# First attention of a two-layer decoder: the second score blocks from three products of high and low parts

## The chip, the cores and the metric

The kernel runs on one core of a Trainium2 chip. Its engines are TensorE (PE: matmuls, with weight loads shown as PEld), VectorE (DVE), ScalarE (ACT), GpSimd (POOL) and SyncE (SP, which issues DMAs). The metric is the device time of one execution in microseconds (us); lower is better.

## The reference

Two decoder layers over `x` of 4 batches, 256 tokens, 256 channels in float32. Each layer is an attention, a graph-like or cross block and a mixture of experts, each followed by a residual and a layer norm. The change touches the first attention alone:

```python
B_, T_, _ = query.shape                     # 4, 256, 256; 16 heads of 128
q = (query @ w_q + b_q).reshape(B_, T_, NUM_HEADS, HEAD_SIZE)
k = (query @ w_k + b_k).reshape(B_, T_, NUM_HEADS, HEAD_SIZE)
v = (query @ w_v + b_v).reshape(B_, T_, NUM_HEADS, HEAD_SIZE)
logits = jnp.einsum('bthd,bThd->bhtT', q, k) * jax.lax.rsqrt(jnp.float32(HEAD_SIZE))
logits = logits - 10000000000.0 * (1.0 - mask)          # causal
weights = jax.nn.softmax(logits, axis=-1)
attn = jnp.einsum('bhtT,bThd->bthd', weights, v).reshape(B_, T_, NUM_HEADS * HEAD_SIZE)
out = attn @ w_o + b_o
```

The reference goes on with a top-k similarity between context rows, masked experts with a top-1 router, a second attention with rotary positions, a cross attention and 16 experts.

## The kernel before

`attention(c, layer, weights)` writes both attentions; `rope` is true for the second. The first works in 16 steps (`PAIRS_OF_HEADS`): steps 0 to 7 take two heads each of batches 0 and 1, steps 8 to 15 the same heads of batches 2 and 3. `STEPS = 2` steps share a group of four heads' weights. All five engines have a program of their own, written out by hand in one block, and each takes its instructions strictly in the order written; semaphores join them.

Values that need more than one pass of rounding are kept as a high part (`_hi`, float32r) and a low part (`_lo`, the rest). `mm3` (L121) makes a product of two such values from three matmuls: high by high (L126), high by low (L127), low by high (L128). The projections, values and output products are made so. The scores are not: they are plain float32 matmuls of `queries` and `keys`, which TensorE shows as two rows each.

**A step on TensorE** (from one block of scores to the next) goes: `scores(s + 1)`; three of the four projection units of step s + 2 (`k0`, `k1`, `q0`: six 128x512 matmuls each); two banks of transposed probabilities of step s; the fourth unit `q1`; the third bank of transposes; `pv(s)`. Every odd s adds four value tiles and two output tiles. A step without these is called short below, one with them long; a short and a long one are a pair. Steps 0 to 13 hold projections, so there are seven pairs of them.

`scores(s)` fills banks 0 to 2: the first query block of each of four (head, batch) units against 128 keys (L767, 128x128), then the second against 256 keys (L773, 128x256).

**Banks.** Projections, `pv`, values and outputs share banks 5 to 7 as a ring of three (`RING`, `claim`): unit n may be written only when VectorE has counted unit n - 3 as emptied (`s_taken`). Banks 3 and 4 take the transposes and are emptied by ScalarE (`pt`, L903).

**VectorE's order in a step:** `peaks(s + 1)` (L1005, mask and row minimum of the negated scores, which ScalarE's exponentials wait for); then for each of the four units `proj` (L987 or L989: add the bias, scale the queries, write 128x512), each followed by two operations of a search for the 76th largest similarity (`threshold`: L1043, L1048, L1050), which has nothing to do with the attention; then two more of these, `inverses(s + 1)` (L1013), `pv(s)` (L1025, the low part of the attended values, which frees their banks), and in a long step the copies of the value tiles (L994) and two additions of outputs (L1032).

**ScalarE's order in a step:** `exps(s + 1)` (L897, eight exponentials), `pt(s)` (L903, three copies of transposes), `pv(s)` (L914, high parts), `norm(s + 1)` (L925).

Of the kernel before, what the change touches and what calls it, by code (L numbers as in the profile page):

```python
# [5 lines left out]
F32R = mybir.dt.float32r  # L6
# [5 lines left out]
P = 128  # L12
# [489 lines left out]
def attention(c, layer, weights):  # L502
# [36 lines left out]
    with ExitStack() as ctx:  # L539
        sb = lambda name, shape, dt=F32: ctx.enter_context(nc.sbuf_tensor(f"a{layer}_{name}", shape, dt))  # L540
        queries, keys = sb("queries", [DH, 2, HALF]), sb("keys", [DH, min(KH, 2), HALF])
# [46 lines left out]
        with nc.Block() as block:  # L588
# [123 lines left out]
            def _(pe):  # L712
# [42 lines left out]
                def scores(s):  # L755
# [8 lines left out]
                    for b in range(B):  # L764
                        j, row = b // 2, b % 2 * T
                        i, at, width = scores_bank(b, 0)
                        last = nc.tensor.matmul(c.banks[i][:, at:at + width], queries[:, j, row:row + P], keys[:, j % keys.shape[1], row:row + width], start=True, stop=True)  # L767
                    last.then_inc(s_scores, 1)
                    for b in range(B):
                        j, row = b // 2, b % 2 * T  # L770
                        i, at, width = scores_bank(b, 1)
                        out = c.banks[i][:, at:at + width]
                        last = nc.tensor.matmul(out, queries[:, j, row + P:row + T], keys[:, j % keys.shape[1], row:row + width], start=True, stop=True)  # L773
                        if at + width == BANK:
                            last.then_inc(s_scores, 1)
# [113 lines left out]
            def _(act):  # L889
                def exps(s):  # L890
# [55 lines left out]
                first_values(range(0, early))  # L946
                exps(0)
                first_values(range(early, NT // 2))
                norm(0)
                for s in range(LAST + 1):  # L950
                    late = s == LAST - 1 or rope and s % STEPS
                    if s < LAST and not late:
                        exps(s + 1)
                    pt(s)
# [11 lines left out]
            def _(dve):  # L966
                def proj(s, u):
# [15 lines left out]
                    else:  # L983
                        head = head_of(s, j) + (0 if what == "q" else HEADS)
                        bias = c.bias_t[:, head:head + 1]
                        if what == "q":
                            last = nc.vector.tensor_scalar(queries[:, j], bank[:], bias, SCALE, ALU.add, ALU.mult)  # L987
                        else:
                            last = nc.vector.tensor_scalar(keys[:, j], bank[:], bias, None, ALU.add)  # L989
# [6 lines left out]
                def peaks(s):  # L996

                    for i in range(3):
# [4 lines left out]
                        for r in range(rows):  # L1003
                            part = c.banks[i][:, r * width:(r + 1) * width]
                            last = nc.vector.tensor_tensor_reduce(part, part, mask, -1.0, 3e38, ALU.add, ALU.min, neg_peak[:, n + r:n + r + 1])  # L1005
# [981 lines left out]
```

## Time and profile before

| | |
|---|---|
| time, median of 3 runs | 898.83 us (893.0 to 900.52) |
| the profiled execution's own time | 897.82 us |
| its span | 896.0 us |
| TensorE busy | 801.3 us, 89% of the span |
| VectorE busy | 576.4 us, 64% |
| ScalarE busy | 424.8 us, 47% |
| GpSimd busy | 499.4 us, 56% |
| mean granted TensorE clock | 0.957 |
| first attention, from its first to its last block of scores | 28.9 to 299.6 us |

Busy time of TensorE includes the pipelined tail of every matmul, so that matmuls that overlap read as one busy stretch; how fast work is issued is read from the starts of rows. A row of a timeline merges instructions of one kind that follow each other: it gives the start, the time from the first start to the last end, and the count (`x8`). What stands in brackets is idle time of the engine just before, and who ended it.

### The profile page before, as it was taken

The numbers are of one execution on the slowest core, as the hardware profiler recorded it, in microseconds if no ns is written. First come the engines' busy times: TensorE is split into PE (matmuls) and PEld (weight loads), VectorE is DVE, ScalarE is ACT, GpSimd is POOL, SyncE is SP. The second block draws the span as 40 slices with busy tenths as digits, with TensorE's granted clock in tenths as the row PEclk, the third lists the DMA queues.
The fourth block names the chain that finished last, engine by engine and source line by source line (L and its number), as shares of the span: only waits on it lengthen the run. The fifth ranks groups of instructions, "written<-read, shape, count | busy, mean of one in ns | idle before, by whom it ended". The sixth has DMA issues, their size and how long they took to land. (4 is left out here: it accounts for less than half of the span.)

```text
span 896.0 us, 14554 instructions
## 1 busy us (share of the span) xinstructions
PE 801.3 (89%) x4727; PEld 686.7 (77%) x4733; DVE 576.4 (64%) x1659; ACT 424.8 (47%) x1193; POOL 499.4 (56%) x409
## 2 busy tenths in 40 slices
PE   7899999999999876693899999998986699999995
PEld 5678888888888765492688888888874488888885
DVE  4796967868768576126677767776737655555555
ACT  5264635636546554260376575666653433232232
POOL 4757277657587351514446555555412367777764
PEclk9999999999999996896999999999999699999998
DMA  6220711212415112553010111011001011111111
GB/s 201 72 94 1 236 45 50 95 43 99 137 36 182 48 54 68 193 119 84 30 53 1 53 53 54 6 49 54 24 1 37 12 35 53 35 53 53 35 41 48
DMA packets 58331, 59.09 MB, mean 66 GB/s; under 512 B 5392, under 2 KB 49312, under 8 KB 58272
## 3 DMA queue, kind: packets, MB, share of 16 engines
q1 hardware_dynamic: 57504, 56.24, 20.3%
q0 software_dynamic: 768, 2.10, 0.7%
q8 instruction: 32, 0.52, 0.2%
q14 instruction: 27, 0.22, 0.1%
HBM read 50.00 MB, written 8.32 MB: 65 GB/s over the span
## 5 line engine op out<-in xcount | busy, mean ns | idle before, releaser
L897 ACT ACTIVATE a_probs<-bank,a_neg_peak 128x128 f32<-128x128 f32 (+1 forms) x256 | 103.2, 429 | 89.2 <-DVE a_neg_peak L1005 89.2
L925 ACT ACTIVATE a_probs<-a_probs,a_row_inv 128x128 f32<-128x128 f32 (+1 forms) x256 | 92.0, 448 | 20.0 <-DVE a_row_inv L1013 20.0
L1005 DVE CUSTOM_DVE_ANT_0 bank<-bank,causal 128x128 f32<-128x128 f32 (+1 forms) x256 | 82.2, 392 | 15.8 <-PE bank L767 15.8
L903 ACT ACTIVATE a_probs_t<-bank 128x512 f32<-128x512 f32 x96 | 53.9, 596 | 74.6 <-PE bank L787 74.5
L126 PE MATMUL bank<-a_wo_hi,a_ot_hi 128*128 128x256 f32 x256 | 74.7, 292 | 7.5 <-DVE a_ot_lo L1025 7.5
L1713 POOL TENSOR_TENSOR d_h_lo<-d_h,d_h_hi 128x512 fp32r<-128x512 f32 x40 | 51.7, 1294 | 53.1 <-ACT d_h_hi L1832 39.6
L406 POOL TENSOR_TENSOR a_wk_hi<-raw_k,one 128x512 fp32r<-128x512 f32 (+1 forms) x24 | 21.6, 902 | 100.8 <-DMA raw_k<-in_L_attn_w_k_dram 61.8
L806 PE MATMUL bank<-a_probs_t,a_vals 128*128 128x256 f32 x256 | 76.4, 380 | 0.0
L1918 DVE TENSOR_TENSOR d_h<-d_silu,bank 128x512 f32<-128x512 f32 x40 | 27.5, 688 | 73.2 <-PE bank L128 73.0
L127 PE MATMUL bank<-a_wo_lo,a_ot_hi 128*128 128x256 f32 x256 | 73.3, 286 | 0.0
L128 PE MATMUL bank<-a_wo_hi,a_ot_lo 128*128 128x256 f32 x256 | 73.2, 286 | 0.0
L1925 DVE SCALAR_TENSOR_TENSOR x<-bank,d_gate,x 128x256 f32<-128x256 f32 x160 | 64.5, 476 | 2.4 <-PE bank L128 0.2
L128 PE MATMUL bank<-xt_hi,d_w_lo 128*128 128x512 f32 x160 | 63.9, 400 | 0.0
L127 PE MATMUL bank<-xt_lo,d_w_hi 128*128 128x512 f32 x160 | 63.9, 399 | 0.0
L126 PE MATMUL bank<-xt_hi,d_w_hi 128*128 128x512 f32 x160 | 63.9, 399 | 0.0
L148 PE MATMUL bank<-idle 128*128 128x512 bf16 x94 | 31.3, 504 | 33.6 <-DMA sim<-y_sorted,b_place 12.4
L773 PE MATMUL bank<-a_keys,a_queries 128*128 128x256 f32 x256 | 60.6, 379 | 0.0
L787 PE MATMUL bank<-ident,a_probs 128*128 128x128 f32 x384 | 53.4, 275 | 6.1 <-ACT a_probs_t L903 6.1
L787 PEld LDWEIGHTS bank<-ident,a_probs 128*128 128x128 f32 x384 | 44.3, 141 | 16.5 <-ACT a_probs_t L903 10.8
L634 POOL TENSOR_TENSOR a_queries<-sim 128x512 f32<-128x512 f32 x32 | 40.7, 1279 | 27.7 <-DVE sim L980 27.7
L980 DVE TENSOR_TENSOR sim<-bank,a_sin 64x512 f32<-64x512 f32 x80 | 55.1, 688 | 1.1
L897 ACT ACTIVATION_READ_ACCUMULATOR a_probs<-bank,a_neg_peak 128x1 f32 x256 | 55.3, 216 | 0.0
(314 smaller groups left out, 2427.6 us busy)
## 6 DMA issues: line engine op xcount, KB each, us to landing
d_raw<-in_L_ffn_we_dram SPq DMA_DIRECT2D x48, 128.0 KB, 2.2
raw_k<-in_L_attn_w_k_dram SPq DMA_DIRECT2D x8, 512.0 KB, 6.5
raw_q<-in_L_attn_w_q_dram SPq DMA_DIRECT2D x8, 512.0 KB, 5.6
raw_v<-in_L_attn_w_v_dram SPq DMA_DIRECT2D x8, 512.0 KB, 7.7
raw_o<-in_L_attn_w_o_dram SPq DMA_DIRECT2D x8, 512.0 KB, 3.6
kv<-_L_ffn_expert_masks_dram SPq DMA_DIRECT2D x16, 256.0 KB, 3.0
kvt<-_L_ffn_expert_masks_dram SPq DMA_DIRECT2D x16, 256.0 KB, 3.4
raw_q<-in_L_attn_Wq_dram SPq DMA_DIRECT2D x8, 512.0 KB, 4.7
```

The source lines that it names most:

```text
L126: nc.tensor.matmul(out, l_hi, r_hi, start=start, stop=False)
L127: nc.tensor.matmul(out, l_hi, r_lo, start=False, stop=False)
L128: return nc.tensor.matmul(out, l_lo, r_hi, start=False, stop=stop)
L773: last = nc.tensor.matmul(out, queries[:, j, row + P:row + T], keys[:, j % keys.shape[1], row:row + width], start=True, stop=True)
L787: last = nc.tensor.transpose(c.banks[3 + turned % 2][:, slot % 4 * P:(slot % 4 + 1) * P], probs[s % 2][:, i, at:at + P], c.ident[:])
L806: nc.tensor.matmul(out, vals_of(s)[:, 2 * i, cols], probs_t[:, at:at + T], start=True, stop=False)
L897: nc.scalar.activation(probs[s % 2][:, i, at:at + width], c.banks[i][:, at:at + width], ACT.Exp, bias=neg_peak[:, n:n + 1], scale=-1.0, ac ...
L903: nc.scalar.activation(probs_t[:, i * BANK:(i + 1) * BANK], c.banks[3 + (3 * s + i) % 2][:], ACT.Copy).then_inc(s_pt_free, 1)
L925: last = nc.scalar.activation(part, part, ACT.Copy, scale=row_inv[:, s % 2, n + r:n + r + 1])
L980: last = nc.vector.tensor_tensor(two(across[to:to + HALF_BLOCK, n % 2]), two(bank[at:at + HALF_BLOCK]), many(sin[at:at + HALF_BLOCK], HALF ...
L1005: last = nc.vector.tensor_tensor_reduce(part, part, mask, -1.0, 3e38, ALU.add, ALU.min, neg_peak[:, n + r:n + r + 1])
L1925: last = nc.vector.scalar_tensor_tensor(c.x[:, t], c.banks[4 + u][:, (t % 2) * D:(t % 2 + 1) * D], g, c.x[:, t], ALU.mult, ALU.add, accum_ ...
```

## The change

In the first attention only, the second score blocks (128 queries by 256 keys) are made by `mm3` instead of one float32 matmul each. For that ScalarE gets a new routine `high(s)`, which writes for each unit of step s the high part with the bias added: all 512 columns of the keys (`keys_hi`), and for the queries only the second block of each batch (`late_hi`, 256 columns). VectorE's `proj` waits for that part (`s_high`), and writes two things for each unit: the float32 part that the first score block still needs (256 columns of `queries` or `keys`), and the low part (`keys_lo` 512 columns, `late_lo` 256). It counts the bank as emptied after the second. The factor `SCALE` moves from the queries to the operation that negates the scores, at no instruction. The first score blocks stay float32 matmuls of the same size. The second attention (`rope`) keeps its code.

```diff
+            queries, keys = sb("queries", [DH, 2, 2, P]), sb("keys", [DH, 2, 2, P])
+            late_hi, late_lo = sb("late_hi", [DH, 2, 2, P], F32R), sb("late_lo", [DH, 2, 2, P], F32R)
+            keys_hi, keys_lo = sb("keys_hi", [DH, 2, HALF], F32R), sb("keys_lo", [DH, 2, HALF], F32R)
+            s_high = c.sem(f"a{layer}_high")
...
-                        last = nc.tensor.matmul(c.banks[i][:, at:at + width], queries[:, j, row:row + P], keys[:, j % keys.shape[1], row:row + width], start=True, stop=True)
+                        l, r = (queries[:, j, row:row + P], keys[:, j % keys.shape[1], row:row + width]) if rope else (queries[:, j, b % 2], keys[:, j, b % 2])
+                        last = nc.tensor.matmul(c.banks[i][:, at:at + width], l, r, start=True, stop=True)
...
-                        last = nc.tensor.matmul(out, queries[:, j, row + P:row + T], keys[:, j % keys.shape[1], row:row + width], start=True, stop=True)
+                        if rope:
+                            last = nc.tensor.matmul(out, queries[:, j, row + P:row + T], keys[:, j % keys.shape[1], row:row + width], start=True, stop=True)
+                        else:
+                            span = slice(row, row + width)
+                            last = mm3(nc, out, late_hi[:, j, b % 2], late_lo[:, j, b % 2], keys_hi[:, j, span], keys_lo[:, j, span], True, True)
...
+                def high(s):
+
+                    for u, (what, j) in enumerate(units(s) if s <= LAST and not rope else ()):
+                        act.wait_ge(s_proj, PROJ_BEFORE[s] + u + 1)
+                        head = head_of(s, j) + (0 if what == "q" else HEADS)
+                        bank = ring_bank("proj", s, u)
+                        if what == "q":
+                            last = nc.scalar.activation(late_hi[:, j], bank[:].rearrange("p (b i t) -> p b i t", b=2, i=2)[:, :, 1], ACT.Identity, bias=c.bias_t[:, head:head + 1])
+                        else:
+                            last = nc.scalar.activation(keys_hi[:, j], bank[:], ACT.Identity, bias=c.bias_t[:, head:head + 1])
+                        last.then_inc(s_high, 1)
...
+                high(0)
                 exps(0)
+                high(1)
                 first_values(range(early, NT // 2))
                 norm(0)
                 for s in range(LAST + 1):
                     late = s == LAST - 1 or rope and s % STEPS
                     if s < LAST and not late:
                         exps(s + 1)
+                    high(s + 2)
                     pt(s)
...
+                        rows = bank[:].rearrange("p (b i t) -> p b i t", b=2, i=2)
+                        dve.wait_ge(s_high, n + 1)
+                        nc.vector.tensor_scalar((queries if what == "q" else keys)[:, j], rows[:, :, 0], bias, None, ALU.add)
                         if what == "q":
-                            last = nc.vector.tensor_scalar(queries[:, j], bank[:], bias, SCALE, ALU.add, ALU.mult)
+                            last = nc.vector.scalar_tensor_tensor(late_lo[:, j], rows[:, :, 1], bias, f32(late_hi[:, j]), ALU.add, ALU.subtract)
                         else:
-                            last = nc.vector.tensor_scalar(keys[:, j], bank[:], bias, None, ALU.add)
+                            last = nc.vector.scalar_tensor_tensor(keys_lo[:, j], bank[:], bias, f32(keys_hi[:, j]), ALU.add, ALU.subtract)
                         last.then_inc(s_taken, 1)
...
-                            last = nc.vector.tensor_tensor_reduce(part, part, mask, -1.0, 3e38, ALU.add, ALU.min, neg_peak[:, n + r:n + r + 1])
+                            last = nc.vector.tensor_tensor_reduce(part, part, mask, -1.0 if rope else -SCALE, 3e38, ALU.add, ALU.min, neg_peak[:, n + r:n + r + 1])
```

ScalarE's rows of one step in the middle of the first attention, before: the exponentials, the copies of transposes, the high parts of the attended values, the normalisation.

```order
L897 ACTIVATE a_probs,a_row_sum<-bank,a_neg_peak 128x128 x4
L897 ACTIVATE a_probs,a_row_sum<-bank,a_neg_peak 128x256 x4
L903 ACTIVATE a_probs_t<-bank 128x512 x3
L914 ACTIVATE a_ot_hi<-bank,bias_t 128x512 x2
L925 ACTIVATE a_probs<-a_probs,a_row_inv 128x128 x4
L925 ACTIVATE a_probs<-a_probs,a_row_inv 128x256 x4
```

The same step of the change (line numbers are those of the changed kernel).

```order
L921 ACTIVATE a_probs,a_row_sum<-bank,a_neg_peak 128x128 x4
L921 ACTIVATE a_probs,a_row_sum<-bank,a_neg_peak 128x256 x4
L911 ACTIVATE a_keys_hi<-bank,bias_t 128x512 x2
L909 ACTIVATE a_late_hi<-bank,bias_t 128x256 x2
L927 ACTIVATE a_probs_t<-bank 128x512 x3
L938 ACTIVATE a_ot_hi<-bank,bias_t 128x512 x2
L949 ACTIVATE a_probs<-a_probs,a_row_inv 128x128 x4
L949 ACTIVATE a_probs<-a_probs,a_row_inv 128x256 x4
```

Four activations now stand behind all eight exponentials and ahead of all three copies of transposes.

VectorE's rows of the last two units of a step and what follows them, before: bias of `q1`, the search, the inverses, the low parts of the attended values.

```order
L987 TENSOR_SCALAR a_queries<-bank,bias_t 128x512
L1048 MAX a_top<-a_work 128x8
L1050 MATCH_REPLACE a_work<-a_top,a_work 128x256
L1048 MAX a_top<-a_work 128x8
L1050 MATCH_REPLACE a_work<-a_top,a_work 128x256
L1013 RECIPROCAL a_row_inv<-a_row_sum 128x4
L1013 RECIPROCAL a_row_inv<-a_row_sum 128x2 x2
L1025 SCALAR_TENSOR_TENSOR a_ot_lo<-bank,bias_t,a_ot_hi 128x512 x2
```

The same place of the change.

```order
L1015 TENSOR_SCALAR a_queries<-bank,bias_t 128x256
L1017 SCALAR_TENSOR_TENSOR a_late_lo<-bank,bias_t,a_late_hi 128x256
L1078 MAX a_top<-a_work 128x8
L1080 MATCH_REPLACE a_work<-a_top,a_work 128x256
L1078 MAX a_top<-a_work 128x8
L1080 MATCH_REPLACE a_work<-a_top,a_work 128x256
L1043 RECIPROCAL a_row_inv<-a_row_sum 128x4
L1043 RECIPROCAL a_row_inv<-a_row_sum 128x2 x2
L1055 SCALAR_TENSOR_TENSOR a_ot_lo<-bank,bias_t,a_ot_hi 128x512 x2
```

Each unit has one operation more, both of which wait for ScalarE; the search stands behind each pair as it stood behind each single one.

TensorE's block of scores, before, with the first rows of the projection behind it.

```order
L767 MATMUL bank<-a_keys,a_queries 128x128 x4
L773 MATMUL bank<-a_keys,a_queries 128x256 x4
L126 MATMUL bank<-xt_hi,a_wk_hi 128x512
L127 MATMUL bank<-xt_lo,a_wk_hi 128x512
L128 MATMUL bank<-xt_hi,a_wk_lo 128x512
```

The same block of the change, its first two units.

```order
L775 MATMUL bank<-a_keys,a_queries 128x128 x4
L126 MATMUL bank<-a_keys_hi,a_late_hi 128x256
L127 MATMUL bank<-a_keys_lo,a_late_hi 128x256
L128 MATMUL bank<-a_keys_hi,a_late_lo 128x256
L126 MATMUL bank<-a_keys_hi,a_late_hi 128x256
L127 MATMUL bank<-a_keys_lo,a_late_hi 128x256
L128 MATMUL bank<-a_keys_hi,a_late_lo 128x256
```

Four float32 matmuls of 256 columns have become twelve products of the same width; their order among the other blocks is as it was.

## Rows read from the trace of the kernel before

**Rows 1.** The page: its head, the span of the profiled execution.

```profile
span 896.0 us, 14554 instructions
```

**Rows 2.** Windows (us, busy time and count by engine, granted clock, DMA): short, long step.

```profile
228.35:240.49 12.14, 12.14 (x71) 10.55 (x69) 10.53 (x35) 5.69 (x20) 7.64 (x4) 1.00 0.27 83
240.49:263.99 23.50, 23.50 (x143) 20.81 (x142) 16.33 (x52) 12.47 (x38) 14.53 (x11) 1.00 0.26 92
```

**Rows 3.** TensorE's waits, 60.9 to 299.6 us, the largest: total, times, longest.

```profile
PE bank L126 <- DVE a_ot_lo L1025: 0.8, 1, 0.8
```

**Rows 4.** Timeline (start, duration, engine, line) of TensorE: output products, then a short step.

```profile
222.61 0.28 PE L126 MATMUL bank<-a_wo_hi,a_ot_hi 128*128 128x256 f32 x1
...
228.35 1.05 PE L767 MATMUL bank<-a_keys,a_queries 128*128 128x128 f32 x8
229.25 1.89 PE L773 MATMUL bank<-a_keys,a_queries 128*128 128x256 f32 x8
...
231.21 0.39 PE L127 MATMUL bank<-xt_lo,a_wk_hi 128*128 128x512 f32 x1
...
235.17 1.03 PE L787 MATMUL bank<-ident,a_probs 128*128 128x128 f32 x8
...
237.43 0.60 PE L787 MATMUL bank<-ident,a_probs 128*128 128x128 f32 x4
```

**Rows 5.** Timeline of VectorE, short then long step: peaks, first unit, low parts.

```profile
229.45 0.30 DVE L1005 CUSTOM_DVE_ANT_0 bank<-bank,causal 128x128 f32<-128x128 f32 x1 [0.20 <-PE bank L767]
...
232.57 0.75 DVE L989 TENSOR_SCALAR a_keys<-bank,bias_t 128x512 f32<-128x512 f32 x1 [0.49 <-PE bank L128]
...
241.19 1.39 DVE L1025 SCALAR_TENSOR_TENSOR a_ot_lo<-bank,bias_t,a_ot_hi 128x512 fp32r<-128x512 f32 x2
...
242.50 0.28 DVE L1005 CUSTOM_DVE_ANT_0 bank<-bank,causal 128x128 f32<-128x128 f32 x1
...
244.98 0.74 DVE L989 TENSOR_SCALAR a_keys<-bank,bias_t 128x512 f32<-128x512 f32 x1
...
252.86 1.45 DVE L1025 SCALAR_TENSOR_TENSOR a_ot_lo<-bank,bias_t,a_ot_hi 128x512 fp32r<-128x512 f32 x2
```

**Rows 6.** Timeline of TensorE in that long step: the second value tile begins.

```profile
254.04 0.40 PE L126 MATMUL bank<-a_wv_hi,xt_hi 128*128 128x512 f32 x1
```

**Rows 7.** Timeline of ScalarE: exponentials of the short step, first and last; of the long, first.

```profile
230.58 0.37 ACT L897 ACTIVATE a_probs<-bank,a_neg_peak 128x128 f32<-128x128 f32 x1 [9.92 <-DVE a_neg_peak L1005]
...
233.67 0.24 ACT L897 ACTIVATION_READ_ACCUMULATOR a_probs<-bank,a_neg_peak 128x1 f32 x1
...
244.04 0.35 ACT L897 ACTIVATE a_probs<-bank,a_neg_peak 128x128 f32<-128x128 f32 x1
```

**Rows 8.** Groups by form (count, then busy us and mean ns) nearest to the new operations.

```profile
L903 ACT ACTIVATE a_probs_t<-bank 128x512 f32<-128x512 f32 x96 | 53.9, 596 | 74.6 <-PE bank L787 74.5
...
L914 ACT ACTIVATE a_ot_hi<-bank,bias_t 128x512 fp32r<-128x512 f32 x32 | 21.9, 690 | 20.1 <-PE bank L807 20.1
...
L1025 DVE SCALAR_TENSOR_TENSOR a_ot_lo<-bank,bias_t,a_ot_hi 128x512 fp32r<-128x512 f32 x32 | 22.6, 738 | 5.6 <-ACT a_ot_hi L914 5.6
...
L1925 DVE SCALAR_TENSOR_TENSOR x<-bank,d_gate,x 128x256 f32<-128x256 f32 x160 | 64.5, 476 | 2.4 <-PE bank L128 0.2
```

**Rows 9.** Timeline of step 0: VectorE's peaks, ScalarE's first exponential, TensorE's third transposes.

```profile
50.81 0.28 DVE L1005 CUSTOM_DVE_ANT_0 bank<-bank,causal 128x128 f32<-128x128 f32 x1
...
53.60 0.34 ACT L897 ACTIVATE a_probs<-bank,a_neg_peak 128x128 f32<-128x128 f32 x1
...
57.42 0.66 PE L787 MATMUL bank<-ident,a_probs 128*128 128x128 f32 x4 [1.63 <-ACT a_probs_t L903]
```

**Rows 10.** Windows as in rows 2, around two waits of TensorE and behind the first.

```profile
36.90:40.40 3.50, 1.59 (x8) 1.01 (x7) 3.33 (x6) 0.00 (x0) 3.42 (x4) 1.00 0.00 0
40.40:43.80 3.40, 3.40 (x10) 2.62 (x9) 2.64 (x8) 0.60 (x1) 2.10 (x2) 0.50 0.01 2
54.00:57.40 3.40, 1.80 (x10) 1.18 (x8) 3.18 (x6) 3.40 (x17) 1.46 (x1) 1.00 0.19 51
```

More of the change, by code:

```diff
@@ L540, in attention @@
         sb = lambda name, shape, dt=F32: ctx.enter_context(nc.sbuf_tensor(f"a{layer}_{name}", shape, dt))
-        queries, keys = sb("queries", [DH, 2, HALF]), sb("keys", [DH, min(KH, 2), HALF])
+        if rope:
+            queries, keys = sb("queries", [DH, 2, HALF]), sb("keys", [DH, min(KH, 2), HALF])
+        else:
[3 more added lines that the diff above has]
+            s_high = c.sem(f"a{layer}_high")
         vals = [sb(f"vals{i}", [P, NT // 2, GROUP * DH]) for i in range(2 if rope else 1)]
@@ L772, in scores @@
                         out = c.banks[i][:, at:at + width]
-                        last = nc.tensor.matmul(out, queries[:, j, row + P:row + T], keys[:, j % keys.shape[1], row:row + width], start=True, stop=True)
+                        if rope:
+                            last = nc.tensor.matmul(out, queries[:, j, row + P:row + T], keys[:, j % keys.shape[1], row:row + width], start=True, stop=True)
+                        else:
+                            span = slice(row, row + width)
+                            last = mm3(nc, out, late_hi[:, j, b % 2], late_lo[:, j, b % 2], keys_hi[:, j, span], keys_lo[:, j, span], True, True)
                         if at + width == BANK:
@@ L889, in _ @@
             def _(act):
+                def high(s):
[5 more added lines that the diff above has]
+                            last = nc.scalar.activation(late_hi[:, j], bank[:].rearrange("p (b i t) -> p b i t", b=2, i=2)[:, :, 1], ACT.Identity, bias=c.bias_t[:, head:head + 1])
+                        else:
+                            last = nc.scalar.activation(keys_hi[:, j], bank[:], ACT.Identity, bias=c.bias_t[:, head:head + 1])
+                        last.then_inc(s_high, 1)
                 def exps(s):
```

## The prediction

> **What bounds the kernel now.** I read the windows first. In a short step of the first attention TensorE is busy 12.14 of 12.14 us at a granted clock of 1.00 (its 2.4 GHz level), in a long one 23.50 of 23.50, ScalarE about half of that, VectorE 10.53 of 12.14 in the short one [rows 2]. Busy time of TensorE holds pipeline tails, so I read its waits next: in thirteen steps its largest total is one wait of 0.8 us [rows 3]. So these steps run at the pace at which TensorE issues, and a pair lasts 35.6 us (228.35 to 263.99) [rows 2].
>
> The reader should then see how close VectorE is behind. In the short step its peaks begin 1.10 us after the scores (228.35, 229.45), in the long one 2.01 us after (240.49, 242.50) [rows 2, 4, 5]: it has lost 0.9 us, because a step without values and outputs gives it more work than TensorE takes time. It loses more in the long step's first half, and regains it while TensorE makes values and outputs. The nearest point comes just before. The second value tile needs the bank that VectorE frees with the first of the two L1025: freed at 252.86 + 0.74 = 253.60, used at 254.04 [rows 5, 6, 8]. **VectorE has 0.44 us to lose in a pair; the rest becomes a wait of TensorE.**
>
> **The change, part by part.**
>
> *TensorE.* 48 products of 256 columns take 222.61 to 228.35, 0.12 us each [rows 4]. The second score block in float32 begins at 229.25; the projection behind it has its second matmul at 231.21 and the block of transposes 17 matmuls later at 235.17, so 0.233 us a matmul and the block ends at 230.98: 1.73 us [rows 4]. Twelve products are 1.44 us. The change removes 0.29 us per block, 4.6 us over 16, if nothing else waits.
>
> *VectorE's operations.* A 128x512 operation from PSUM with bias is 0.74 us, a 128x256 one 0.476, and two L1025 in a row take 1.39 or 1.45 instead of 1.48: an operation beside another overlaps by 0.03 to 0.09 [rows 5, 8]. A key unit keeps its 0.74 and gets a 128x256, +0.40 with the larger overlap, which I take, +0.48 without. A query unit swaps 0.74 for two of 0.476, +0.14 with the same overlap, +0.21 without. Two of each per step: 1.08 us, at most 1.38. A pair costs **2.2 us** (bounds 1.9 and 2.8).
>
> *ScalarE's operations.* `keys_hi` is the form of L914, 0.69 us; `late_hi`, half as wide, lies between that and the 0.35 of a 128x128 exponential with a bias; I take 0.49 [rows 7, 8]. Together 2.4 us per step, on an engine with room for them [rows 2]. What they cost is their place in the queue, not their sum.
>
> *The new wait on VectorE.* `proj` of `k0` now needs `keys_hi`, which ScalarE makes only after all eight exponentials. Behind that wait on VectorE stand the other three units, ten search operations, the inverses, the low parts, the next peaks.
> - Short step: exponentials begin 1.13 us after the peaks began (229.45, 230.58) and last 3.33 (to 233.91) [rows 5, 7]. Add 0.69 for `keys_hi`: VectorE starts `k0` 5.17 us after its peaks began; before it was 3.12 (232.57) [rows 5]. It loses **2.05 us**.
> - Long step: exponentials begin 1.54 us after the peaks (242.50, 244.04), since ScalarE's normalisation is just ahead; plus 3.33 and 0.69, and 0.03 to hand over, 5.59, before 2.48 (244.98) [rows 5, 7]. It loses **3.1 us**.
>
> *What that makes of a pair.* VectorE frees the bank of the second value tile 2.2 + 2.05 + 3.1 = 7.35 us later, less the 0.44 it had, plus about 0.1 for the hand-over: TensorE starts that tile **7.0 us** later. The time saved in the score blocks does not help: the tile waits for VectorE whenever TensorE comes. After it VectorE has room again: at the start of the short step it stood idle 0.20 us until the scores came [rows 5], so each pair begins with nothing owed.
>
> *TensorE's other waits lie inside these 7.0 us.* `pt` now stands behind the high part of `q1`, which TensorE projects only after the second bank of transposes. Before, the third bank followed `q1` at once (237.43) [rows 4]. Now it waits for 0.2 of hand-over (as `k0` waits from the end of its matmuls, 231.21 - 0.23 + 1.40 = 232.38, to 232.57), 0.49 of `late_hi` and 0.60 of one `pt` [rows 4, 5, 8]: 1.3 us per step, 1.0 net of the score block. The long step starts with VectorE 4.1 us behind (2.01 plus 2.05 plus 1.08, less the 1.0 by which the scores come later). There `q1` needs the bank of `k0`, freed at 4.1 + 5.6 + 1.1 = 10.8 us after the scores; its turn comes at 6.82 + 0.87 - 0.29 = 7.4 (0.87 is the eight transposes, from 235.17 to where `q1`'s six matmuls of 0.233 must begin to end at 237.43) [rows 4]. So a wait of about 3.4 us, then 1.3 us for `pt`. `pv` then ends near 16.6 us, and the second value tile could follow at 18; VectorE frees its bank only at about 19.4. These waits are covered.
>
> *The first pair* is worse. In step 0 exponentials begin 2.79 us after the peaks (50.81, 53.60) [rows 9], so `k0` starts at 2.79 + 3.33 + 0.69 + 0.03 = 6.8 instead of about 2.5: 4.3 in place of 2.05. And its long step has no slack: the 0.8 us wait of rows 3 is there (VectorE's low parts late). So 4.3 + 3.1 + 2.2 = 9.6 us. That step also shows the chain already at work before the change: late peaks, late exponentials, late `pt`, and TensorE waits 1.63 us for the third transposes [rows 9].
>
> *The clock.* After a stretch of 3.5 us in which TensorE was busy 1.59, the granted clock was 0.50 (1.2 GHz) for the next 3.4 us; in step 0, with 1.80 busy of 3.4, it was 1.00 [rows 10]. My long step has waits of 3.4 and 1.3 us with 1.4 of work between. So I expect a half-clock stretch in most long steps. On `q1`, the transposes and `pv` it costs up to 1.7 us, and these have 18 against 19.4 to give: hidden. I take 0 in the sum. A rule of the Trainium skill speaks for more: TensorE: Matmul & The Clock Gate, section HAM oscillation, tells of a kernel that fell to the low clock in every turn of its loop since every turn had a wait. By it the loss would recur in all seven pairs: 962 or 974 us in place of 950, worked out as a rival below.
>
> *Sum.* Six pairs of 7.0, the first 9.6, +0.5 at the start (one high part and one operation more before the first scores; 0 to 1), -0.3 for the last score block, which no projection follows: 42.0 + 9.6 + 0.5 - 0.3 = **+51.8 us**. The profiled execution took 897.8 of its own (span 896.0 [rows 1] and 1.8 around it), the median of the runs is 1.0 higher. 897.8 + 51.8 = 949.6, with the median **950 us**. The rest of the kernel waits for this attention and shifts with it.
>
> **The rivals.**
> - *Only ScalarE's order costs.* VectorE's lag is taken up by TensorE's own new waits, and each of 14 steps grows by 1.0: +14 - 0.6 (0.29 for each of two score blocks outside these steps), **911 us**. For it: in the short step this wait alone sets the end. Against: 5.15 us of VectorE's new idle time in a pair face 0.44 of slack [rows 5, 6].
> - *The clock costs on top.* One half-clock stretch per pair on values or outputs, where nothing hides it, costs 1.7 us: 7 x 1.7 = 12, **962 us**; two, **974 us**. For it: the half-clock stretch of rows 10, behind a wait of 1.9 us. Against: the waits lie ahead of `pv`, and the stretch behind them was 3.4 us long. The rule named above is this one.
> - *Not slower: nothing waits.* The score blocks give 4.6 us and the rest is covered: **894 us**. It decides where `k0` is freed before `q1`'s turn, 7.4 us after the scores, in both steps. In the short step this nearly holds (1.10 + 5.17 + 1.14 = 7.4); in the long one the exponentials would have to begin 3.4 us earlier than they can behind the peaks, and `pt` would have to be ready although it stands behind `q1`. I see nothing in the rows that gives this.
> - *VectorE's operations dearer than single rows.* At 2.8 us a pair and with search copies held up, 7.0 becomes 7.8: **955 us**, inside my case's own range.
>
> **How the numbers follow.** My chain 0.72, only ScalarE's order 0.10, the clock on top 0.12, nothing waits 0.04, something else 0.02. My chain's own range is 938 to 962: the bounds of VectorE's price move it by -2 to +4, half a us in the two waits of each pair by 7, the first pair by 3. The range for 8 in 10 is 926 to 972; it takes in most of the clock's case and leaves out the two low ones. About 1% is what a measurement of this kernel can tell from no change. Of the cases only "nothing waits" lies within 1%: faster by over 1% 0.02, within 1% 0.04, slower by over 1% 0.94.
>
> **What the profile would show.** VectorE idle ahead of the first operation of `k0` in each of 14 steps, on ScalarE's `keys_hi`, some 2.5 us in short steps and 3.1 in long ones, 35 to 45 us in all. TensorE waiting for `k0`'s low part ahead of `q1` in the long steps (3 to 4 us each), for `pt` ahead of the third transposes in all 14 (1.2 to 1.4), for L1055's low part ahead of the second value tile (about 1, seven times). Short steps of about 13.2 us, long ones of 29.4. Score blocks of 2.3 us in place of 2.6. Half-clock stretches in the long steps. I am wrong if VectorE's waits on `keys_hi` stay under 1 us, if long steps stay under 26 us, or if the second value tile waits for nothing.

## The result and the profile after

The changed kernel took **951.64 us** (median of 4 runs, 949.44 to 955.18), the kernel before beside it 899.67 (4 runs); the ratio is **1.058, 95% interval 1.055 to 1.062**. The profiled execution took 950.47 us; its span is 948.7, that of before 896.0 [rows 1].

First the head of the page, then windows: a pair without a half-clock stretch (a stretch in which the granted clock is at its lower level, 1.2 GHz), and a long step that has one (columns as in rows 2). Windows start where the weights of a block of scores begin to load.

```profile
span 948.7 us, 14874 instructions
...
PE 814.6 (86%) x4791; PEld 690.7 (73%) x4797; DVE 589.9 (62%) x1723; ACT 457.7 (48%) x1257; POOL 499.3 (53%) x409
```

```profile
182.54:196.14 13.60, 12.54 (x75) 10.50 (x74) 10.02 (x35) 7.71 (x24) 6.09 (x4) 1.00 0.47 155
196.14:225.07 28.93, 24.14 (x145) 20.66 (x145) 18.77 (x59) 14.59 (x42) 15.91 (x11) 1.00 0.00 1
...
238.67:268.60 29.93, 26.28 (x145) 22.60 (x145) 18.95 (x59) 14.47 (x42) 20.34 (x16) 0.89 0.06 21
```

The short step grew from 12.14 to 13.60 us, the long one from 23.50 to 28.93 [rows 2]. TensorE, which filled both, now stands idle 1.06 and 4.79 us in them. VectorE does not fill them either: 10.02 of 13.60, 18.77 of 28.93. No engine is full here, so the bound must be a chain from engine to engine. The waits of TensorE, then of VectorE, over the 14 steps with projections (46 to 354.5 us) name its links; the same list for TensorE before was rows 3.

```profile
PE bank L126 <- DVE a_keys_lo L1019: 21.9, 8, 4.7
PE bank L799 <- ACT a_probs_t L927: 14.8, 14, 1.1
PE bank L126 <- DVE a_ot_lo L1055: 3.7, 4, 0.9
```

```profile
DVE a_keys L1015 <- ACT a_keys_hi L911: 40.0, 14, 4.2
DVE x L1062 <- PE bank L128: 28.4, 13, 2.2
```

VectorE waits in each of 14 steps for ScalarE's `keys_hi`, 40.0 us in all. The second of its rows, 2.2 us ahead of an output addition, is no link of the chain: the kernel before has it too (46 to 300 us).

```profile
DVE x L1032 <- PE bank L128: 30.6, 14, 2.2
```

The timeline of the long step that starts at 196.14 shows the chain link by link (rows with a wait; VectorE, TensorE, then ScalarE and TensorE).

```profile
205.11 0.48 DVE L1015 TENSOR_SCALAR a_keys<-bank,bias_t 128x256 f32<-128x256 f32 x1 [2.83 <-ACT a_keys_hi L911]
...
206.40 0.47 PE L126 MATMUL bank<-xt_hi,a_wq_hi 128*128 128x512 f32 x1 [2.59 <-DVE a_keys_lo L1019]
...
208.07 0.47 ACT L909 ACTIVATE a_late_hi<-bank,bias_t 128x256 fp32r<-128x256 f32 x1 [2.12 <-PE bank L128]
...
209.08 0.66 PE L799 MATMUL bank<-ident,a_probs 128*128 128x128 f32 x4 [1.05 <-ACT a_probs_t L927]
...
215.13 0.50 PE L126 MATMUL bank<-a_wv_hi,xt_hi 128*128 128x512 f32 x1 [0.93 <-DVE a_ot_lo L1055]
```

VectorE waits 2.83 us for `keys_hi`; TensorE waits 2.59 for the bank of `k0`; ScalarE waits 2.12 for `q1`, with `pt` behind it; TensorE waits 1.05 for `pt`; and the second value tile waits 0.93 for VectorE, the wait that sets the step. Its counterpart before followed the bank by 0.44 us [rows 5, 6].

The operations themselves cost about what the nearest rows said: groups by form, first attention (count, busy us and mean ns).

```profile
L1015 DVE TENSOR_SCALAR a_keys<-bank,bias_t 128x256 f32<-128x256 f32 x32 | 15.4, 480 | 47.3 <-ACT a_keys_hi L911 47.2
...
L1019 DVE SCALAR_TENSOR_TENSOR a_keys_lo<-bank,bias_t,a_keys_hi 128x512 fp32r<-128x512 f32 x32 | 23.7, 742 | 0.0
...
L909 ACT ACTIVATE a_late_hi<-bank,bias_t 128x256 fp32r<-128x256 f32 x32 | 15.4, 482 | 36.0 <-PE bank L128 36.0
```

### The profile page after: what moved, and what is told of

Its sections match the earlier page's. It is cut to its first block and busy times, and to the rows that moved or that the text cites. A ratio compares the mean times of both kernels' runs of the same rounds, so it can differ in the third digit from the quotient of the medians.

```text
span 948.7 us, 14874 instructions
## 1 busy us (share of the span) xinstructions
PE 814.6 (86%) x4791; PEld 690.7 (73%) x4797; DVE 589.9 (62%) x1723; ACT 457.7 (48%) x1257; POOL 499.3 (53%) x409
## 5 line engine op out<-in xcount | busy, mean ns | idle before, releaser
L818 PE MATMUL bank<-a_probs_t,a_vals 128*128 128x256 f32 x256 | 81.7, 403 | 0.0
L799 PE MATMUL bank<-ident,a_probs 128*128 128x128 f32 x384 | 56.2, 284 | 20.5 <-ACT a_probs_t L927 19.3
L126 PE MATMUL bank<-xt_hi,a_wq_hi 128*128 128x512 f32 x128 | 53.4, 417 | 22.6 <-DVE a_keys_lo L1019 22.6
L819 PEld LDWEIGHTS bank<-a_probs_t,a_vals 128*128 128x128 f32 x256 | 51.7, 202 | 8.0
```

The costliest lines, as they stand in the source:

```text
L126: nc.tensor.matmul(out, l_hi, r_hi, start=start, stop=False)
L799: last = nc.tensor.transpose(c.banks[3 + turned % 2][:, slot % 4 * P:(slot % 4 + 1) * P], probs[s % 2][:, i, at:at + P], c.ident[:])
L818: nc.tensor.matmul(out, vals_of(s)[:, 2 * i, cols], probs_t[:, at:at + T], start=True, stop=False)
L819: last = nc.tensor.matmul(out[:, P:], vals_of(s)[:, 2 * i + 1, cols], probs_t[:, at + T:at + T + P], start=False, stop=True)
```

## The experiments

A pair below is counted from the start of one odd block of scores to the next; "the six pairs" are all but the first. Before: 35.63 (one 35.87), the first 39.2. After: 42.2 to 44.0, the first 50.3.

**q1_late: the high part of `q1` behind the second copy of transposes.**

```
-                    high(s + 2)
+                    high(s + 2, range(3))
...in pt(s), ahead of the third wait for transposes:
+                        if i == 2:
+                            high(s + 2, range(3, 4))
```

> The changed kernel with one move on ScalarE: the high part of q1 stands behind the second copy of transposes instead of ahead of the first. VectorE-chain theory: TensorE's 14 waits for pt (14.8 us in all) vanish, but the second value tile of each pair still waits for VectorE, so the pair is as long as before except where a half-clock stretch made TensorE's own path the longer one (three long steps, about 1.3 us each). 945 to 951 us. Only-ScalarE's-order theory: 1.0 us less in each of 14 steps, about 937 us or lower.

947.81 us, ratio 1.0554 (1.0531 to 1.0576). The wait for `pt` left the list, and the six pairs take 42.2 to 42.6: the short step is still 13.6 us. TensorE waits for `k0` as before, and now elsewhere too, the largest shares between 60 and 335 us being

```profile
PE bank L126 <- DVE a_keys_lo L1023: 22.7, 8, 4.7
PE bank L126 <- DVE a_ot_lo L1059: 5.3, 6, 0.9
PE bank L818 <- DVE a_late_lo L1021: 2.4, 9, 0.3
PE bank L775 <- DVE a_late_lo L1021: 1.7, 6, 0.3
```

all for VectorE. The last of them stands in the change already, behind the wait for `pt`: at the end of each of its six short steps the weights of the next block wait 0.16 to 0.18 us for the low part of `q1`.

```profile
196.14 0.97 PEld L775 LDWEIGHTS bank<-a_keys,a_queries 128*128 128x128 f32 x8 [0.16 <-DVE a_late_lo L1017]
```

A wait of a microsecond in every step, named in the profile, cost nearly nothing here: behind it stood a later one. "Only ScalarE's order" falls as the account of the change as it is. In the traces the last block of scores comes 6.0 us sooner than in the change; 4.2 of that lie in the three pairs that held half-clock stretches, 1.8 in the first pair. The clock falls in q1_late too, but under cover: of two long steps of the same length, one has it.

```profile
150.29:179.24 28.95, 24.42 (x143) 20.83 (x144) 18.74 (x59) 14.29 (x42) 16.46 (x11) 1.00 0.00 1
192.84:221.76 28.92, 25.41 (x143) 22.00 (x144) 18.77 (x59) 14.34 (x42) 16.06 (x11) 0.94 0.00 1
```

**k0_early: the high part of `k0` behind four of the eight exponentials; both_orders: this and q1_late together.**

```
-                        exps(s + 1)
-                    high(s + 2)
+                        exps(s + 1, s + 2)
+                    high(s + 2, range(1, 4) if s < LAST - 1 else range(4))
...in exps(s, early), between the two query blocks:
+                        if q and early is not None:
+                            high(early, range(1))
```

> The changed kernel with the other move on ScalarE alone: the high part of k0 stands behind the first four exponentials instead of behind all eight; q1 stays ahead of pt. VectorE-chain theory: VectorE starts k0 3.6 us after its peaks began in both kinds of step instead of 5.2 and 5.6 (before the change 3.1 and 2.5), so a pair loses 2.2 for operations, 0.5 and 1.2 for k0 and some 0.4 for k1, less 0.44 of slack: 3.9 us instead of 7.0. TensorE's long waits for k0's low part vanish and with them the half-clock stretches (about 4 us). 924 to 931 us. Only-ScalarE's-order theory: pt still stands behind q1, so no change, 950 us.

> Both moves on ScalarE together: k0's high part behind the first four exponentials, q1's behind the second copy of transposes. VectorE-chain theory: what is left is VectorE's own loss, some 3.9 us a pair, which the second move does not change: 922 to 929 us, 0 to 3 below the kernel with k0 alone moved. Only-ScalarE's-order theory: 14 us less than with k0 alone moved, and the 4.6 us of the products show: below 900.

929.59 us, 1.0352 (1.0327 to 1.0376), and 929.06, 1.0352 (1.0324 to 1.038). One activation moved by four places in its queue gives back 22 us of 52. In k0_early the steps are 13.13 and 26.1, in both_orders 12.17 and 27.1, and the pair is 39.2 to 39.3 in both: what TensorE gains in the short step it waits for in the long one, so VectorE's chain sets the pair and not TensorE's own waits. In both, the second value tile waits for VectorE in all seven long steps (k0_early, then both_orders):

```profile
PE bank L126 <- DVE a_ot_lo L1059: 6.5, 7, 0.9
PE bank L126 <- DVE a_ot_lo L1061: 6.5, 7, 0.9
```

That both moves together would come under 900 is refuted: 3.6 to 3.7 us a pair are left. The last two pairs take 40.6 to 40.7; the last section says what the rows show there.

**four_products: the low by low product added to each second score block.**

```
-                            last = mm3(nc, out, late_hi[:, j, b % 2], late_lo[:, j, b % 2], keys_hi[:, j, span], keys_lo[:, j, span], True, True)
+                            mm3(nc, out, late_hi[:, j, b % 2], late_lo[:, j, b % 2], keys_hi[:, j, span], keys_lo[:, j, span], True, False)
+                            last = nc.tensor.matmul(out, late_lo[:, j, b % 2], keys_lo[:, j, span], start=False, stop=True)
```

> The changed kernel with a fourth product (low by low) in each second score block, four more 128x256 matmuls per step, 0.48 us each step at 0.12, 7.7 us over 16 steps. VectorE-chain theory: in the undisturbed pairs the second value tile waits for VectorE, so nearly all of it is hidden, and only pairs with a half-clock stretch and the two steps without projections show it: +0.5 to +4 us, 952 to 956. If TensorE's issue were the bound: +7.7, 959 us.

950.31 us, 1.0584 (1.0557 to 1.0611), against 951.64 for the change, and below the 952 to 956 expected: TensorE's extra 0.48 us a block shows in no pair, they are 42.2 to 44.0 as before. In the traces the last block of scores comes 1.6 us later than in the change, 1.1 of which is there at the first block already. TensorE does not bound these pairs any more. Sixteen products (1.92 us) take even longer than the float32 block (1.73), so the 0.29 us a block that the change removes is worth nothing there.

**before_more_ops: the kernel before with one more 128x256 operation on VectorE for each unit, and nothing else.**

```
+                        nc.vector.tensor_scalar(extra[:, u], bank[:].rearrange("p (b i t) -> p b i t", b=2, i=2)[:, :, 0], bias, None, ALU.add)
```

> The kernel before with one operation more per projection unit on VectorE (the bias added to 128x256 of the bank, into a place that nobody reads), no new wait. VectorE-chain theory: eight more per pair at 0.40 is 3.2 us, less the 0.44 us of slack, plus 0.1 of hand-over: 2.9 us a pair, 3.3 in the first: 918 us (914 to 923). If VectorE's lag were taken up elsewhere: 898 us.

923.14 us, 1.0261 (1.0218 to 1.0304). Four of the six pairs are 38.3 (one 38.7), the last two 40.2. Eight operations of 0.40 us net are 3.2 us a pair; less the 0.44 of slack, 2.76 was to be expected, and +2.64 was measured. So the slack read off two rows [rows 5, 6] and the price per operation hold, without ScalarE's part. The time came out 0.1 above the expected range, with the last two pairs 2 us longer than the others.

**search_first: four search operations ahead of `k0` on VectorE; balanced: the 20 operations spread by step, 6 in the short one, 14 in the long one, 10 of these among the value copies and outputs; the edit shown is that of balanced.**

```
+                        at = (0, 2, 3, 4, 5, 6) if s % STEPS == 0 else (6, 8, 9, 9, 10, 10)
+                        threshold(tile, at[0], at[1])
                         for u in range(count):
                             proj(s + 2, u)
-                            threshold(tile, search + 2 * u, search + 2 * u + 2)
+                            threshold(tile, at[u + 1], at[u + 2])
...among the value copies, and ahead of the two output additions:
+                                threshold(tile, 10 + u, 11 + u)
+                                threshold(tile, 14 + 3 * u, 17 + 3 * u)
```

> The changed kernel with four of each step's ten search operations moved ahead of k0 on VectorE, to fill its wait for keys_hi; ScalarE as in the change. VectorE-chain theory: the idle time ahead of k0 falls from 47 us to under 15, the second value tile no longer waits most, and TensorE's own waits (pt in every step, k0's low part) are what is left, about 3 us a pair: 916 to 926 us. If the wait for keys_hi were not the cause: 950 us.

> The changed kernel with VectorE relieved: a short step does six search operations, a long one four beside its units and ten among the copies of values and additions of outputs, where VectorE has room. ScalarE's order as in the change. VectorE then owes nothing, so this shows ScalarE's order by itself: pt behind q1 costs 1.0 net in each step, and in the long step exponentials still begin late (normalisation), so q1 waits some 1.5 us for k0: about 3.9 us a pair, 925 us (915 to 930). Only-ScalarE's-order theory as I priced it: 911 us.

search_first: 934.93 us, 1.0385 (1.0342 to 1.0428), a miss by 9 us. balanced: 928.07, 1.0318 (1.0267 to 1.0369), in its range. Steps: 13.9 and 25.97, then 13.35 and 25.96. Both fill VectorE's wait with work that it has to do anyway, and then TensorE's own waits, which were covered in the change, set the steps. The waits of TensorE in a pair of balanced:

```profile
183.72 0.66 PE L799 MATMUL bank<-ident,a_probs 128*128 128x128 f32 x4 [1.05 <-ACT a_probs_t L927]
...
195.66 0.47 PE L126 MATMUL bank<-xt_hi,a_wq_hi 128*128 128x512 f32 x1 [1.27 <-DVE a_keys_lo L1019]
198.34 0.66 PE L799 MATMUL bank<-ident,a_probs 128*128 128x128 f32 x4 [1.05 <-ACT a_probs_t L927]
```

They add up to 3.37 us. The pair is 39.30, against 35.07 where nothing waits (next experiment): 4.23. Row against row of these two kernels, each wait of 1.05 us puts off what follows by 1.28 and the one of 1.27 by 1.50: the tail of the matmul ahead counts as busy, and the rows behind start a little slower. Another 0.22 shows as no wait at all. In the short step `q1` begins that much later than in the next experiment, 0.15 us after VectorE has freed the bank of `k0` (180.88), and the tail of the transposes hides it.

```profile
180.14 0.74 DVE L1019 SCALAR_TENSOR_TENSOR a_keys_lo<-bank,bias_t,a_keys_hi 128x512 fp32r<-128x512 f32 x1
...
181.03 0.47 PE L126 MATMUL bank<-xt_hi,a_wq_hi 128*128 128x512 f32 x1
```

search_first has a fourth, 0.53 us for `k0` in the short step, and takes 39.87, 0.57 more. I had expected about 3 us a pair, from the waits for `pt` and what VectorE would still lose; the wait of TensorE for `k0` in the long step was missing from that.

**balanced_orders: balanced, with each high part where its bank is ready: `k0` and `k1` among the exponentials, `q0` and `q1` between the copies of transposes.**

```
...in exps(s, early), ahead of the second query block and in its middle:
+                        if q and early is not None:
+                            high(early, range(1))
...
+                            if q and b == 2 and early is not None:
+                                high(early, range(1, 2))
...in pt(s), ahead of the waits for the second and third transposes:
+                        if i:
+                            high(s + 2, range(i + 1, i + 2))
```

> Both causes taken away: the search spread as in the kernel called balanced, and on ScalarE k0's and k1's high parts among the exponentials, q0's and q1's between the copies of transposes. If the two causes are all there is, TensorE's issue is the bound again and the products' 4.6 us show, less up to 0.4 us per long step: 893 to 899 us. If something else of the change costs, it stays well above 900.

896.58 us, 0.9969 (0.9939 to 0.9998). The steps are 11.86 and 23.21, in all six pairs: each 0.28 us shorter than before. Only now does the saving on TensorE appear, with all of ScalarE's and VectorE's additional work still there. The first pair is 42.4, 3.2 more than before. I put that down to the search over the last tile of similarities (20 operations), which stands on VectorE ahead of step 0; the next run takes it away.

**spread_orders: this search taken from the start, two operations to each long step ahead of the second output addition, six to step 14; before_spread: the kernel before with exactly the searches of spread_orders.**

```
-                    threshold(NT - 1, u, u + 1)
...in the long steps, ahead of the second output addition:
+                                    threshold(NT - 1, s - 1, s + 1, work_last, top_last)
...in step 14, ahead of the inverses:
+                            threshold(NT - 1, s, 2 * ROUNDS, work_last, top_last)
```

> balanced_orders with the search on the last tile of similarities taken off the start: its 20 operations (about 8 us between the projections of step 1 and the inverses of step 0) go, two to each long step ahead of the second output addition (where VectorE idles 0.89 us) and six to step 14 (where it idles 2.6 us). Theory: in balanced_orders the first pair was 42.27 us against 35.07 of the others because of this search; it falls to 36 to 38, the other pairs stay at 35.1 to 35.6, step 14 costs up to 0.5 more: 896.6 - 5 + 1 = 892, 889 to 895. Rival: the first pair is long for another reason (the start's own chain of high parts and value copies), then it stays above 41 and the time is 896 or more.

> The kernel before (plain float32 score blocks, no high parts on ScalarE) with exactly the search placement of spread_orders. Theory: its pairs are bound by TensorE's issue and stay at 35.6; only the first pair falls, 39.06 to 36 or 37: 899.2 - 2.5 = 896.7, 895 to 898.5. So spread_orders stands 4 to 5 us below it, which is what the three products save on TensorE (0.28 us in each of 16 score blocks, 4.5 us). Rival: the new placement helps the kernel before by more than that, 893 or less, and then the three products bring nothing even where all the rest is hidden.

spread_orders: **887.73 us, 0.9894 (0.9864 to 0.9925)**, the fastest kernel here. before_spread: 892.5, 0.9932 (0.9907 to 0.9957). The first pairs are 35.4 and 35.7. Both times came out some 4 us below the middle of what was expected, and under its lower end: the block ahead of the first pair shrank too, from 17.38 us in the kernel before to 14.41 and 13.70. The windows of one pair, spread_orders and then before_spread:

```profile
185.84:220.91 35.07, 35.07 (x219) 31.20 (x218) 30.73 (x99) 21.92 (x66) 23.83 (x18) 1.00 0.26 91
```

```profile
185.13:220.76 35.63, 35.63 (x210) 31.34 (x209) 28.68 (x90) 18.16 (x58) 24.56 (x18) 1.00 0.26 90
```

TensorE is full in both, VectorE has 2.05 us and ScalarE 3.8 us more work in the first, and the pair is 0.56 shorter: 0.28 us a step is what the three products are worth in the pace of the steps, where all that feeds them is hidden. From the second block of scores to the last the two kernels differ by 3.7 us (spread_orders, then before_spread).

```profile
45.09:290.94 245.85, 245.85 (x1514) 218.46 (x1512) 212.96 (x680) 158.34 (x473) 163.48 (x102) 1.00 0.30 97
```

```profile
42.37:291.91 249.54, 249.54 (x1458) 219.53 (x1456) 199.87 (x624) 132.38 (x417) 163.22 (x102) 1.00 0.29 96
```

The end-to-end times do not show this sum. They are 4.8 us apart, close to the 4.5 of 16 blocks at 0.28, but that is luck: in the traces spread_orders is 2.7 us late at the second block (45.09 for 42.37) and so only 1.0 ahead at the last. From that block on the code is the same in both but for the block itself, and took 593.4 us in the first profiled execution and 600.6 in the other; over the twelve profiled executions of this document the rest of the kernel takes between these two. How much of the 4.8 the products account for stays open. The rival of before_spread said that below 893 they would bring nothing: at 892.5 the placement did help the kernel before by more than I expected, but each pair still differs by 0.56.

## Why the prediction was right, point by point

- *TensorE, 1.44 us a block, "doesn't help".* Right. In the long step that starts at 238.67 the block goes from 239.59 to the projection's first matmul at 241.09, 1.50. That it helps nothing there is shown by four_products, and that it is worth 0.28 by spread_orders.
- *VectorE's operations, 2.2 us a pair, 0.44 of slack.* Right: VectorE's busy time went from 26.86 [rows 2] to 28.79 in the two pairs shown, 1.93 more, and from 26.78 to 28.86 in the mean of the six pairs, 2.08 more. before_more_ops fits the slack.
- *The wait for `keys_hi`, 2.05 and 3.1 us.* Right in size and place: VectorE starts `k0` 5.16 us after its peaks in the short step that begins at 182.54 (peaks 183.75, `k0` 188.91), where 5.17 was worked out. In the long step from 238.67 it is 5.45 (242.18 to 247.63), where I had 5.59. The rows of VectorE in the short step, then in the long one:

```profile
183.75 0.30 DVE L1035 CUSTOM_DVE_ANT_0 bank<-bank,causal 128x128 f32<-128x128 f32 x1 [0.20 <-PE bank L775]
...
188.91 0.48 DVE L1015 TENSOR_SCALAR a_keys<-bank,bias_t 128x256 f32<-128x256 f32 x1 [2.53 <-ACT a_keys_hi L911]
...
242.18 0.29 DVE L1035 CUSTOM_DVE_ANT_0 bank<-bank,causal 128x128 f32<-128x128 f32 x1
...
247.63 0.48 DVE L1015 TENSOR_SCALAR a_keys<-bank,bias_t 128x256 f32<-128x256 f32 x1 [2.83 <-ACT a_keys_hi L911]
```

  VectorE's idle time ahead of `k0` is 40.0 us over 14 steps; 35 to 45 was forecast. k0_early shows what the place in the queue costs: with half of the exponentials taken from ahead of it, a pair is 3.0 to 3.3 us shorter. The operations alone, 2.08 less the slack of 0.44, are the smaller part of the 6.6 to 6.9 us.
- *The pair, +7.0.* Without a half-clock stretch it was +6.6 to +6.9. The split is off: short steps 13.60 for 13.2, long ones 28.6 to 28.9 for 29.4. The 13.2 held only the wait for `pt`; the short step also has the late start of `q1` behind the bank of `k0` (as in balanced) and the wait of the next block for the low part of `q1` (shown at q1_late), which the prediction does not name. A short step that is longer leaves VectorE less behind in the long one.
- *TensorE's own waits are covered.* Right: `pt` 14 times at 1.1, covered (q1_late); `q1` waits for `k0` 2.6 us, not 3.4; the second value tile 0.93, about 1 forecast. Where VectorE's lag was gone they were no longer covered, and my price for the rival "only ScalarE's order" (911 us; its terms add up to 912) was too low: balanced is that case, at 928. I had counted 1.0 us a step for `pt` and no wait for `k0`, nor the 0.2 us that a wait costs beyond its row.
- *The first pair, +9.6.* Mis-sized: +11.2 (39.2 to 50.3). VectorE's rows give the parts, of the change and then of the kernel before; the pair starts at 46.04 and 46.29, the first peaks of the kernel before at 50.81 [rows 9].

```profile
51.98 0.28 DVE L1035 CUSTOM_DVE_ANT_0 bank<-bank,causal 128x128 f32<-128x128 f32 x1
58.75 0.48 DVE L1015 TENSOR_SCALAR a_keys<-bank,bias_t 128x256 f32<-128x256 f32 x1 [4.16 <-ACT a_keys_hi L911]
...
70.10 0.75 DVE L1055 SCALAR_TENSOR_TENSOR a_ot_lo<-bank,bias_t,a_ot_hi 128x512 fp32r<-128x512 f32 x1 [0.93 <-ACT a_ot_hi L938]
70.77 0.29 DVE L1035 CUSTOM_DVE_ANT_0 bank<-bank,causal 128x128 f32<-128x128 f32 x1
...
76.72 0.48 DVE L1015 TENSOR_SCALAR a_keys<-bank,bias_t 128x256 f32<-128x256 f32 x1 [3.33 <-ACT a_keys_hi L911]
...
85.66 1.39 DVE L1055 SCALAR_TENSOR_TENSOR a_ot_lo<-bank,bias_t,a_ot_hi 128x512 fp32r<-128x512 f32 x2
```

```profile
53.28 0.74 DVE L989 TENSOR_SCALAR a_keys<-bank,bias_t 128x512 f32<-128x512 f32 x1
53.95 1.66 DVE L1043 COPY a_work<-sim 128x256 f32<-128x256 f32 x1
...
64.38 0.29 DVE L1005 CUSTOM_DVE_ANT_0 bank<-bank,causal 128x128 f32<-128x128 f32 x1
...
66.86 0.75 DVE L989 TENSOR_SCALAR a_keys<-bank,bias_t 128x512 f32<-128x512 f32 x1
...
74.75 1.39 DVE L1025 SCALAR_TENSOR_TENSOR a_ot_lo<-bank,bias_t,a_ot_hi 128x512 fp32r<-128x512 f32 x2
```

  What the sum lacked is the start: the peaks begin 5.94 us into the pair instead of 4.52, since TensorE comes sooner while the search over the last tile, which stands ahead of them, ends later: +1.42. The wait for `k0` came as worked out, 6.77 us behind the peaks for 6.8, instead of 2.47: +4.30. Up to the next peaks it is +0.92, up to `k0` of the long step +3.47 (3.1 forecast), up to its low parts +1.05. The clock fell too: step 0 ran at a granted clock of 0.78, its counterpart before at 1.00, and VectorE waits 0.15 and 0.93 us for ScalarE's high parts of its attended values, which come late from TensorE. The search's copy, 0.28 us for 1.66, gives back more than that.
- *The clock, 0 in the sum.* Here the step failed in part. Half-clock stretches came, but not in most long steps and not wholly hidden: three of six had them, and took 29.9 to 30.4 us, the others 28.6 to 28.9: about 1.3 each, 3.9 in all. I had allowed 1.4 us of cover for a cost of up to 1.7, which by itself leaves 0.3 open; the 0.93 that the second value tile still waits elsewhere is what there was, and in the steps with half clock this wait is gone: TensorE is the late one. In the kernel of which the Trainium skill tells (TensorE: Matmul & The Clock Gate, section HAM oscillation) every turn fell; the trace agrees that a loop with a wait in it can keep falling, and differs in the number, three turns of these six. The rows ahead of the fall do not tell which steps it hits: the long step at 196.14 (clock 1.00) and the one at 238.67 (0.89) have the same two waits, 2.59 and 1.05 us. In the second they are

```profile
248.92 0.53 PE L126 MATMUL bank<-xt_hi,a_wq_hi 128*128 128x512 f32 x1 [2.59 <-DVE a_keys_lo L1019]
...
252.64 1.11 PE L799 MATMUL bank<-ident,a_probs 128*128 128x128 f32 x4 [1.05 <-ACT a_probs_t L927]
```

- *The sum.* Measured against the spans: six pairs +44.1 (42.0), first pair +11.2 (9.6), up to its start -0.25 (+0.5; the first scores come 0.95 later, the next follow 1.2 sooner, in a block whose granted clock was 0.90 before, with the half-clock stretch of rows 10, and is 1.00 now), the rest of the kernel -2.3 (-0.3): +52.7 for +51.8. So 950 for 951.6 rests on right main terms and on errors of 1 to 4 us that cancel: the clock and the first pair upward, the cheaper undisturbed pairs and a shorter rest downward. That the rest was 2.0 us shorter than forecast tells nothing: from one profiled execution here to another the rest takes 593.4 to 600.6 us. (The bounds given for my chain add up to 938 to 964, not 962; the wider range holds either way.)

## What to carry to other kernels

An operation that moves to another engine costs its place in that engine's queue before it costs its duration: some 2 us of ScalarE's time a step (22.30 us a pair for 18.16), put behind eight exponentials, with 2.1 us a pair more on VectorE, made an attention 20% longer; put where its input becomes ready, with VectorE's work spread, it left TensorE full. When TensorE is full and another engine runs 0.4 us behind it, compute what each new wait does to that second engine, pair by pair; a wait that the profile names on TensorE may be only the cover over a longer one. And to know what a saving is worth, first spread the work on the other engines so that nothing waits: the 0.28 us a step was there all along, and came to light only with such an order. Read it there from the steps; the end-to-end times vary by more.

## What the runs showed of the hardware

*A copy on VectorE waits for GpSimd.* The last two pairs of k0_early, both_orders and before_more_ops are 1.3 to 2 us longer than the others, and in each of them a short operation took six to eight times its time. In the timeline of before_more_ops, GpSimd and VectorE:

```profile
247.25 2.39 POOL L409 TENSOR_TENSOR a_wo_lo<-raw_o,a_wo_hi 128x1024 fp32r<-128x1024 f32 x1
247.54 2.25 DVE L1045 COPY a_work<-sim 128x256 f32<-128x256 f32 x1
```

The copy from SBUF to SBUF begins the search and takes 0.28 us at its shortest; here it starts inside GpSimd's operation and ends 0.15 us after it. The kernel before has the same, out of the way, at its start; the second and third row are its slowest copy and one of its fastest.

```profile
33.24 4.62 POOL L694 TENSOR_TENSOR x<-x,rows 128x2048 f32<-128x2048 f32 x1
33.91 4.09 DVE L1043 COPY a_work<-sim 128x256 f32<-128x256 f32 x1
...
90.46 0.28 DVE L1043 COPY a_work<-sim 128x256 f32<-128x256 f32 x1
```

The Trainium skill (SBUF — State Buffer, section Who interferes with whom) describes this as an exclusive lock on a pair of ports that VectorE and GpSimd share; the trace agrees, 4.09 us for 0.28. Over the twelve traces, copies of the search that meet no GpSimd operation take 0.28 or 0.29 us, and one that starts inside such an operation ends 0.14 to 0.25 us after it. So a VectorE that is delayed can move such a copy onto a GpSimd operation that it had missed: in the kernel before, the copies of the last two pairs took 0.51 and 0.28 us. No run moved the copy by itself, so that the lock makes these pairs long is read from the rows, not shown by an experiment.

*Three products of parts against one float32 product.* A float32 score block of eight matmuls of 256 columns is 1.73 us [rows 4], its twelve replacements 1.44 to 1.50: 17% at most, and 0.28 us in the pace of the steps.
